# Transposes and evictions of rows, context and O placed elsewhere in the steps of a decoder layer's attention pipelines

**Profiler page.** How to read it: one execution, slowest core, us unless ns; L and a number is a source line. 1 busy time by engine, 2 the same in 40 slices (tenths; PEclk the granted TensorE clock), 3 DMA queues, 4 the chain that set the end, 5 groups by cost and what they waited for, 6 DMA issues and landing times.

```text
span 1450.0 us, 52001 instructions
## 1 busy us (share of the span) xinstructions
PE 1213.1 (84%) x19272; PEld 814.2 (56%) x19272; DVE 1218.0 (84%) x3130; ACT 991.9 (68%) x1912; POOL 818.1 (56%) x1252
## 2 busy tenths in 40 slices
PE   3888888885888888888888888885999969898897
PEld 2566666663666666667777677764455533333332
DVE  3899999984899999998888888783678779999999
ACT  2888888883787788778888887883444435555554
POOL 3899999952266666654444343445233326666665
PEclk9999999996999999999999999998999979999999
DMA  6100000000000000000000000000000000000000
GB/s 173 54 2 3 3 3 3 3 2 1 3 2 3 3 3 3 2 3 17 17 13 16 13 16 13 16 6 2 0 1 0 0 3 15 17 16 16 16 16 19
DMA packets 25696, 18.80 MB, mean 13 GB/s; under 512 B 3888, under 2 KB 22816, under 8 KB 25504
## 3 DMA queue, kind: packets, MB, share of 16 engines
q1 hardware_dynamic: 25504, 16.00, 3.9%
HBM read 11.80 MB, written 4.19 MB: 11 GB/s over the span
## 4 chain that ended last, share of the span: by engine, by line
PE 34%; DVE 33%; issue 17%; ACT 12%; POOL 1%; DVEq 1%; DMA 1%; SPq 1%; ACTq 1%; POOLq 0%
DVE negm L709 6%; DVE V L1247 5%; PE SS L946 4%; PE B L968 4%; PE PB L568 3%; DVE T L354 3%; DVE QK L765 3%; PE B L225 2%; DVE P L354 2%; PE SS L503 2%; DVE V L1217 2%; DVE st6c L775 2%; PE PB L283 2%; PE PB L286 2%; PE PB L571 2%
## 5 line engine op out<-in xcount | busy, mean ns | idle before, releaser
L709 DVE TENSOR_REDUCE negm<-SS 128x8 bf16<-128x1024 f32 (+1 forms) x256 | 304.3, 1189 | 42.9 <-PE SS L503 39.4
L839 POOL TENSOR_TENSOR r<-r,mvc 128x256 f32<-128x256 f32 x64 | 39.2, 612 | 227.5 <-DVE mvc L791 227.5
L511 PE MATMUL SS<-mT,sel 32*128 32x128 bf16 (+1 forms) x2048 | 149.8, 222 | 1.0 <-ACT T L636 0.9
L515 PE MATMUL SS<-QKT 32*128 32x128 f16 (+1 forms) x2048 | 142.5, 215 | 0.0
L1171 PE MATMUL SS<-w_e,P 128*128 128x512 f32 x256 | 121.5, 619 | 17.6 <-DVE V L1247 16.5
L1204 POOL TENSOR_TENSOR P<-P 128x512 f32<-128x512 f32 x64 | 82.0, 1281 | 87.4 <-ACT P L1188 87.4
L503 PE MATMUL SS<-QKT 32*128 32x128 f16 (+1 forms) x2048 | 100.7, 216 | 27.6 <-DVE negm L709 10.6
L515 PEld LDWEIGHTS SS<-QKT 32*128 32x128 f16 (+1 forms) x2048 | 109.4, 111 | 0.0
L511 PEld LDWEIGHTS SS<-mT,sel 32*128 32x128 bf16 (+1 forms) x2048 | 105.8, 110 | 1.9 <-ACT T L636 1.7
L503 PEld LDWEIGHTS SS<-QKT 32*128 32x128 f16 x2048 | 71.3, 93 | 56.0 <-DVE negm L709 44.1
L1171 PEld LDWEIGHTS SS<-w_e,P 128*128 128x128 f32 x256 | 47.5, 195 | 88.5 <-issue 50.0
(11 more groups left out here) (221 smaller groups left out, 3860.9 us busy)
## 6 DMA issues: line engine op xcount, KB each, us to landing
out_dram<-O SPq DMA_DIRECT2D x64, 64.0 KB, 1.5
cx<-in_ctx SPq DMA_DIRECT2D x32, 120.0 KB, 2.2
mask_rows<-in_mask_Bx1xS2x_bk SPq DMA_DIRECT2D x1, 960.0 KB, 11.5
w_f<-in_L_xattn_ffW SPq DMA_DIRECT2D x2, 256.0 KB, 3.4
X<-in_x SPq DMA_DIRECT2D x1, 256.0 KB, 2.9
gb<-in_L_xattn_g SPq DMA_DIRECT2D x3, 64.0 KB, 4.8
gb<-in_L_xattn_b SPq DMA_DIRECT2D x3, 64.0 KB, 5.7
id<-in_c_ident SPq DMA_DIRECT2D x1, 64.0 KB, 2.5
```

What stands on the lines that cost most here:

```text
L511: pe.matmul(SS[0:nkt, 2 + j % 2, h, :], sel[r, NG * bt + h, 0:nkt], mT[r, :], start=True, stop=False)
L515: mm = pe.matmul(SS[0:nkt, 2 + j % 2, h, :], QKT[r, p, bt, 1, h, 0:nkt], QKT[r, p, bt, 0, h, :], start=False, stop=True)
L709: v.tensor_reduce(negm[:, 2 * u:2 * u + 2, NG * b:NG * b + NG], SS[:, 0:2, :, 0:nk], AX, ALU.max, negate=True).then_inc(pa["max"].sem, 1)
```

**Timings so far.**

- median of 3 runs: 1451.0 us (1450.36 to 1454.11)
- the profiled execution: 1451.82 us, span 1450.0 us
- busy over the span: PE 84%, DVE 84%, ACT 68%, POOL 56%

**Computes.**

```python
# latent attention: 16 heads, 8 + 4 features a head
Q = concat(c_q @ W_UQ, rope(c_q @ W_QR)); K = concat(c_kv @ W_UK, rope(x @ W_KR)); V = c_kv @ W_UV
weights = softmax(where(causal, clip(Q @ K^T, -80, 80), -inf) / sqrt(12))
x = x + (weights @ V) @ W_O                      # on layernorm(x)

def mha(q_in, k_in, qW, wW, oW, mask=None):      # keys are the values too
    q = (q_in @ qW).reshape(b, l, HEAD_DIM, N_HEADS)
    k = (k_in @ wW).reshape(b, m, HEAD_DIM, N_HEADS)
    s = einsum('bldn,bmdn->blmn', q, k)
    w = softmax(where(mask, -1e9, s) / sqrt(HEAD_DIM), axis=2)
    return einsum('blmn,bmdn->bldn', w, k).reshape(b, l, 128) @ oW
x = layer_norm(x + mha(x, x, q1W, w1W, o1W), g1, b1)
x = layer_norm(x + mha(x, ctx, q2W, w2W, o2W, mask), g2, b2)   # ctx: 120 tokens
```

**Change tried.** Latent attention: TensorE transposes the rows (`xn`) right behind the transposes of O^T instead of behind those of Q and K, and does W_O's matmuls before the second half of P V instead of after it. ScalarE's stream is unchanged there.

Pair steps: the rows (and the context in cross-attention) of a pair are transposed and evicted in the step of its norm, one step ahead of its projection. In self-attention this stands behind the fourth slot; in cross-attention the rows stand before the third slot and the context before the fourth. The transposes of O and their eviction move from before the second slot and Exp to behind them.

```diff
--- before.py
+++ after.py
@@ -235,6 +235,13 @@
                     mm = pe.transpose(B2[:, c * 128:(c + 1) * 128],
                                       OT[:, c // 2, c % 2 * 128:(c % 2 + 1) * 128], id32[:])
                 mm.then_inc(m["OTt"].sem, 1)
+            if proj is not None:
+                pe.wait_ge(m["took"].sem, m["took"].at(g - 2))
+                pe.wait_ge(m["xn"].sem, m["xn"].at(proj + 1))
+                for b in range(2):
+                    mm = pe.transpose(B3[:, b * 128:(b + 1) * 128], xn[:, b, :], id32[:])
+                if outp is None:
+                    mm.then_inc(m["xo_ps"].sem, 1)
             if vals is not None:
                 values(0)
             if split is not None:
@@ -247,16 +254,12 @@
                             mm = pe.transpose((B0h, B1)[b][:, t, h, :],
                                               mQK[:, b, t, 4 * h:4 * h + 4, :].rearrange("t h r -> t (h r)"), id16[:])
                     mm.then_inc(m["qA_ps" if b == 0 else "qB_ps"].sem, 1)
-            if proj is not None or outp is not None:
-                pe.wait_ge(m["took"].sem, m["took"].at(g - 2))
-                if proj is not None:
-                    pe.wait_ge(m["xn"].sem, m["xn"].at(proj + 1))
-                    for b in range(2):
-                        mm = pe.transpose(B3[:, b * 128:(b + 1) * 128], xn[:, b, :], id32[:])
-                if outp is not None:
-                    pe.wait_ge(m["O"].sem, m["O"].at(outp + 1))
-                    for b in range(2):
-                        mm = pe.transpose(B3[:, 256 + b * 128:256 + (b + 1) * 128], O[:, b, :], id32[:])
+            if outp is not None:
+                if proj is None:
+                    pe.wait_ge(m["took"].sem, m["took"].at(g - 2))
+                pe.wait_ge(m["O"].sem, m["O"].at(outp + 1))
+                for b in range(2):
+                    mm = pe.transpose(B3[:, 256 + b * 128:256 + (b + 1) * 128], O[:, b, :], id32[:])
                 mm.then_inc(m["xo_ps"].sem, 1)
             if soft is not None:
                 scores(1)
@@ -269,13 +272,13 @@
                         mm = pe.transpose(B0h[:, b, h, :],
                                           mQK[:, b, 2, 4 * h:4 * h + 4, :].rearrange("t h r -> t (h r)"), id16[:])
                 mm.then_inc(m["k2_ps"].sem, 1)
+            if outp is not None:
+                pe.wait_ge(m["xo"].sem, m["xo"].at(g + 3))
+                for b in range(2):
+                    mm = pe.matmul(B3[:, b * 128:(b + 1) * 128], OTT[:, b, :], w_o[:, 0, :], start=True, stop=True)
+                mm.then_inc(m["wo"].sem, 1)
             if vals is not None:
                 values(1)
-            if outp is not None:
-                pe.wait_ge(m["xo"].sem, m["xo"].at(g + 3))
-                for b in range(2):
-                    mm = pe.matmul(B3[:, b * 128:(b + 1) * 128], OTT[:, b, :], w_o[:, 0, :], start=True, stop=True)
-                mm.then_inc(m["wo"].sem, 1)
             if proj is not None:
                 pe.wait_ge(m["xo"].sem, m["xo"].at(g + 3))
                 if split is not None:
@@ -536,26 +539,22 @@
                                            PP[1 - p][0:nk, b, h % NJ, h // NJ, :], start=(i == 0), stop=(i == 1))
                 mm.then_inc(pa["PV"].sem, 1)
 
+            def rows():
+                if norm is not None:
+                    s = norm
+                    pe.wait_ge(pa["xn"].sem, pa["xn"].at(s + 1))
+                    pe.wait_ge(pa["took"].sem, pa["took"].at(s - 5))
+                    pe.wait_ge(pa["mT"].sem, pa["mT"].at(s - 2))
+                    for b in range(2):
+                        mm = pe.transpose(B3[:, b * 128:(b + 1) * 128], xn[:, b, :], id32[:])
+                    mm.then_inc(pa["xnT_ps"].sem, 1)
+
             if tran is not None:
                 pe.wait_ge(pa["OT"].sem, pa["OT"].at(2 * tran + 2))
                 for c in range(4):
                     mm = pe.transpose(B2[:, c * 128:(c + 1) * 128],
                                       OT[:, c // 2, c % 2 * 128:(c % 2 + 1) * 128], id32[:])
                 mm.then_inc(pa["OTt"].sem, 1)
-            if proj is not None:
-                s = proj
-                if cross(2):
-                    pe.wait_ge(s_ctx[p], 8 * (s - NP - p) + 16)
-                    pe.wait_ge(pa["qkA"].sem, pa["qkA"].at(s))
-                    for b in range(2):
-                        mm = pe.transpose(B1f[:, b * 128:(b + 1) * 128], cx[:, p, b, :], id32[:])
-                    mm.then_inc(pa["cxT_ps"].sem, 1)
-                pe.wait_ge(pa["xn"].sem, pa["xn"].at(s + 1))
-                pe.wait_ge(pa["took"].sem, pa["took"].at(s - 5))
-                pe.wait_ge(pa["mT"].sem, pa["mT"].at(s - 1))
-                for b in range(2):
-                    mm = pe.transpose(B3[:, b * 128:(b + 1) * 128], xn[:, b, :], id32[:])
-                mm.then_inc(pa["xnT_ps"].sem, 1)
             slot(0)
             if proj is not None:
                 s = proj
@@ -580,6 +579,7 @@
                     mm = pe.matmul(B3[:, b * 128:(b + 1) * 128], OTT[:, b, :], w_o[:, 2 if cross(-3) else 1, :],
                                    start=True, stop=True)
                 mm.then_inc(pa["wo"].sem, 1)
+            slot(1)
             if tran is not None:
                 s = tran
                 pe.wait_ge(pa["O"].sem, pa["O"].at(s + 1))
@@ -588,19 +588,31 @@
                 for b in range(2):
                     mm = pe.transpose(B1f[:, b * 128:(b + 1) * 128], O[:, b, :], id32[:])
                 mm.then_inc(pa["O_ps"].sem, 1)
-            slot(1)
             if vals is not None:
                 values(0)
+            if cross(3):
+                rows()
             slot(2)
             if vals is not None:
                 values(1)
+            if norm is not None and cross(3):
+                s = norm
+                pe.wait_ge(s_ctx[1 - p], 8 * (s - NP - (1 - p)) + 16)
+                pe.wait_ge(pa["OTT"].sem, pa["OTT"].at(tran + 1))
+                for b in range(2):
+                    mm = pe.transpose(B1f[:, b * 128:(b + 1) * 128], cx[:, 1 - p, b, :], id32[:])
+                mm.then_inc(pa["cxT_ps"].sem, 1)
             slot(3)
+            if not cross(3):
+                rows()
             if proj is not None:
                 s = proj
                 pe.wait_ge(pa["lo"].sem, pa["lo"].at(s + 1))
                 pe.wait_ge(pa["qkA"].sem, pa["qkA"].at(s))
                 if tran is not None:
                     pe.wait_ge(pa["OTT"].sem, pa["OTT"].at(tran + 1))
+                if norm is not None and cross(3):
+                    pe.wait_ge(pa["cxT"].sem, pa["cxT"].at(norm + 1))
                 for c in range(8):
                     mm = pe.transpose(B1[:, c // NG, c % NG, :],
                                       QK[:, c // NG, 0, 4 * (c % NG):4 * (c % NG) + 4, :].rearrange("t h r -> t (h r)"),
@@ -616,8 +628,8 @@
                 pe.wait_ge(pa["max"].sem, pa["max"].at(4 * s + 4))
                 if outp is not None:
                     pe.wait_ge(pa["took"].sem, pa["took"].at(outp + 1))
-                if proj is not None:
-                    pe.wait_ge(pa["xnT"].sem, pa["xnT"].at(proj + 1))
+                if norm is not None:
+                    pe.wait_ge(pa["xnT"].sem, pa["xnT"].at(norm + 1))
                 pe.transpose(B3m, negm[:].rearrange("t j r -> t (j r)"), idb[:]).then_inc(pa["mT_ps"].sem, 1)
 
         def act_pair(act, p4, cross, norm, proj, score, soft, vals, tran, outp):
@@ -644,15 +656,13 @@
                 act.wait_ge(pa["OTt"].sem, pa["OTt"].at(s))
                 act.activation(OT[:, b, :], B2[:, b * 256:(b + 1) * 256], ACT.Copy).then_inc(pa["OT"].sem, 1)
 
-            if proj is not None:
-                s = proj
-                act.wait_ge(pa["xnT_ps"].sem, pa["xnT_ps"].at(s + 1))
-                act.wait_ge(pa["proj"].sem, pa["proj"].at(s))
-                act.activation(xnT[:].rearrange("d b t -> d (b t)"), B3[:, 0:256], ACT.Copy).then_inc(pa["xnT"].sem, 1)
-                if cross(2):
-                    act.wait_ge(pa["cxT_ps"].sem, pa["cxT_ps"].at(s + 1))
-                    act.activation(cxT[:].rearrange("d b t -> d (b t)"), B1f[:, 0:256], ACT.Copy
-                                   ).then_inc(pa["cxT"].sem, 1)
+            def rows():
+                if norm is not None:
+                    s = norm
+                    act.wait_ge(pa["xnT_ps"].sem, pa["xnT_ps"].at(s + 1))
+                    act.wait_ge(pa["proj"].sem, pa["proj"].at(s))
+                    act.activation(xnT[:].rearrange("d b t -> d (b t)"), B3[:, 0:256], ACT.Copy).then_inc(pa["xnT"].sem, 1)
+
             if soft is not None:
                 exps(0)
             if proj is not None:
@@ -669,22 +679,32 @@
                 act.activation(V[:, (p4 + 2) % 4].rearrange("t n (i r) -> t n i r", i=3)[:, :, 0:3:2, 0:DH],
                                B0[:, 256:512].rearrange("t (n i d) -> t n i d", i=2, d=DH),
```

(18 more changed lines are left out.)

**Effect.** New time over old: 0.9822, so faster.

The changed kernel takes 1426.2 us (median of 4 runs, 1422.1 to 1428.4) against 1450.8 us (median of 4); the ratio on record is 0.9822, with a 95% interval of 0.9807 to 0.9838. So the gain is 1.8% and clear of the scatter. Its profiled execution took 1422.12 us, with a span of 1420.3 us; the fastest of the four. TensorE's granted clock was 1.00 of full speed in the same three stretches as before (120 to 220, 520 to 620 and 820 to 920 us), so the clock is not the cause.

What follows compares the result with a forecast made beforehand. The prediction took each step to be bound by a ring of waits between TensorE, VectorE and ScalarE, with no work removed. Savings of 6, 10 and 14 us gave 1421 us; allowing 3 us for edges and couplings made 1424 us, range 1405 to 1443.

Steps and rivals of the forecast that it cites:

- Self-attention, said to give 0.3 us a step (10 us): Self-attention: with rows a step ahead the projection starts about 0.35 us earlier; 0.3 us x 32 steps, 10 us.
- Cross-attention, said to give 0.45 us a step (14 us): Cross-attention: evictions leave the ways to projection and third score slot; about half of 0.98 us stays, 0.45 us x 32.
- the 0.55 us counted for O's eviction: Cross-attention: O's eviction leaves the way to the second Exp, for which the third score slot waits 0.55 us.
- the first term: Cross-attention: the rows' and context's evictions leave the way to the projection, the second being 0.41 us.
- The limit that it named: Cross-attention: the third slot now stands behind GpSimd's rows, so of 0.98 us about 0.5 us is left.
- Latent attention, said to give 0.2 us a step (6 us): Latent attention: W_O's matmuls before the second half of P V fill a 0.32 us wait; 0.2 us x 32 steps.
- The way to the other side: Pair steps: new waits for GpSimd's rows and the rows' eviction cost a net 0.3 us each: 1470 us; slower 0.11.
- The sum: All three stages: 30 us saved, less 3 us for edges of the stages and couplings not followed.

**Why the prediction was right, and where its terms were off.**

The forecast was 1424 us within 1405 to 1443; measured were 1426.2 us, against 1450.8 before. The main cause of the gain is that two groups of transposes and evictions no longer stand between VectorE and its inputs in the 64 pair steps: steps of self-attention fell from 9.71 to 9.22 us and steps of cross-attention from 10.15 to 9.66 us, and the pair steps together by 25.2 us in the trace. Moved alone, the rows and the context took the kernel to 1432.1 us, O's transposes and eviction alone to 1437.6 us.

- **Self-attention, said to give 0.3 us a step (10 us): 0.49.** The forecast said that the projection starts about 0.35 us earlier once the rows are a step ahead, and that VectorE gets 0.3 us of it. This way exists and is smaller: with the rows moved alone the projection started 0.18 us earlier in the step, as it still waited for the eviction of Q and K, the residual 0.22 us earlier, and the step lost 0.22 us. The other 0.28 us is what O's move alone gave, and the forecast counted nothing for it in this stage. It is hard to see in a profile: a maximum that followed the instruction ahead of it by 0.47 us followed it by 0.34 once its scores were there sooner, and in neither kernel is that time listed as a wait. One term was too large and one was left out.
- **Cross-attention, said to give 0.45 us a step (14 us): 0.49.** The size was right, its make-up only in part. The forecast said that two evictions leave the way to the projection (0.41 us), that O's eviction leaves the way to the third score slot (0.55 us), and that of the two, which it put at 0.98 us together (the rows give 0.96), half is lost because this slot would then stand behind GpSimd's copy of the rows. The rows and the context moved alone gave the whole 0.49 us; O's move on top of them gave nothing there, though it gave 0.28 us alone. So the 0.55 us counted for O's eviction brought nothing beside the first term, and that the forecast came so near is in part luck. The limit that it named is real: the third maximum started 5.2 us after VectorE's product for O with O moved and without. With GpSimd's copy of the next rows moved ahead of its layer norm, nothing else changed, the step fell from 9.66 to 9.45 us and the kernel took 1418.8 us (0.9763 of the kernel before, where the change alone is 0.9822), and with O then put back the step was 9.55 us. So what sets the step of the changed kernel there is a ring of waits through GpSimd: VectorE's statistics, GpSimd's layer norm, its copy, the rows' transposes, the third slot, the maxima, the statistics. What sets the 9.45 us was not looked for.
- **Latent attention, said to give 0.2 us a step (6 us): 0.08.** Mis-sized. W_O's matmuls before the second half of P V save the 0.32 us wait for a clip, but in the changed kernel they wait 0.24 us themselves, for ScalarE's eviction of O and rows. With this order alone, rows as before, they also started only 0.05 us after that eviction's end, and a step took 9.22 us, as in the whole change. So moving the rows gave nothing. That this eviction is what keeps back the rest of the 0.2 us is argued; no run had it earlier.
- **The way to the other side** was that TensorE behind GpSimd's rows and the maxima behind the rows' eviction would cost more than is saved. The first wait exists: without it a step of cross-attention is 0.21 us shorter. The second does not show in the changed kernel: in cross-attention ScalarE waits 0.29 us for the transposed maxima before and after, and in self-attention that wait fell from 0.77 to 0.50 us, as the rows' eviction fills part of it. It appears when the rows of cross-attention are put behind the fourth slot: TensorE then waits 0.39 us for their eviction, and a step takes 9.74 us instead of 9.66.
- **The sum.** The three errors in the steps (+0.19, +0.04 and -0.12 us) add up to 3.5 us over 32 steps each. Steady steps alone would give 33.9 us; the span fell by 29.7, so the first and last steps took back about 4, where the forecast had taken off 3 for them. The medians fell by 24.6 us, of 27 forecast: the profiled execution was the fastest of its four.

The Trainium skill, in Perfetto Trace Analysis, Identifying the Most-Contended Engine, advises to take the engine with the highest occupancy and optimize it first, and to judge TensorE by its share of peak FLOPs and its weight loads, not by the busy time of its matmuls. In self-attention the trace agrees: VectorE was 93% busy before, the most of all, and each part of the gain is a stretch of its step that got shorter. In cross-attention the measurement differs: in the changed kernel GpSimd was the least busy, 44% over 100 us, against 83% of VectorE, 86% of ScalarE and 74% of TensorE's weight loads, and moving one 0.40 us copy of it took 0.21 us off each step.

**What to carry to other kernels.**

When work moves a step ahead in a pipeline across engines, ask which engine must now deliver earlier in the same step, and change its order of work too: here GpSimd's copy of the rows stood behind a layer norm of 4 us, and putting it ahead of that layer norm took another 0.21 us off each step. Try the parts of such a change one at a time: here two parts that shortened different stretches of one busy engine's step added up (0.22 and 0.28 us gave 0.49), and two that ended at the same wait did not (0.49 and 0.28 us gave 0.49). The idle time that a profile lists is not all that an engine can gain: compare the starts of the same two instructions in both kernels, as some of the gain (0.13 us between the residual and the second maximum) was in no listed wait.

**What the runs showed of the hardware.**

An instruction of VectorE can start before the one ahead of it has ended by the profile. In self-attention the second maximum started 0.34 us after the residual, which takes 0.42 us, where its last score matmul ended 0.08 us after the residual's start (O behind); it started 0.47 us after it where that matmul ended 0.30 us after it (before). So it started 0.08 us ahead of the residual's end or 0.05 us behind it, and no idle time is listed in either case. The first maximum started 0.44 us after O's product of 0.59 us with the rows alone, 0.15 us ahead of its end, and 0.58 us after it before. Ends of matmuls are modelled, so the 0.08 and 0.30 us are estimates.

GpSimd's small operations take different times in different stages. The addition on 128x2 values, in latent attention and in cross-attention of the changed kernel:

```profile
155.07 1.53 DVE L357 SCALAR_TENSOR_TENSOR P<-P,causal 128x1024 f32<-128x1024 f32 x1
...
155.49 1.20 POOL L452 TENSOR_SCALAR veps<-mv 128x2 f32<-128x2 f32 x1
```

```profile
842.29 0.22 POOL L821 TENSOR_SCALAR vepsc<-mvc 128x2 f32<-128x2 f32 x1
```

It took 1.19 or 1.20 us in each of the 26 steps of latent attention that were read, where it runs during VectorE's clip, and 0.22 us in each of 24 steps of cross-attention and in self-attention. The clip reads two operands from SBUF, the exponentials and the causal mask. The Trainium skill, GPSIMD Engine Reference, Specifications, says that GpSimd shares its SBUF interfaces with VectorE and contends with instructions of two SBUF inputs; these rows agree, but no run took the clip away, so the cause of the 1 us is argued, not shown.
